# Fourteen 512-column weight products as three single-pass products of high and low parts

**Profile.** One profiled execution on the slowest core, in us unless ns is written; L12 is line 12 of the kernel. 1 busy time (PEld: TensorE's weight loads), 2 busy tenths in 40 slices (PEclk: granted clock), 3 DMA queues, 4 the chain that ended last, 5 costly groups with the idle time before them and its releaser, 6 DMA issues.

```text
span 310.5 us, 4982 instructions; the slowest of 8 cores (308.6 to 310.5 us)
## 1 busy us (share of the span) xinstructions
PE 293.3 (94%) x1651; PEld 215.4 (69%) x1651; DVE 210.6 (68%) x751; ACT 200.3 (65%) x428; POOL 91.2 (29%) x149
## 2 busy tenths in 40 slices
PE   8899999999998999989999999999989998999991
PEld 7776667667664444668568999867767866787781
DVE  0889976986576876741054656786556878899866
ACT  1667776569448886655375666675235379999850
POOL 0558987563100000320000011040022330285561
PEclk9999999999999999999999999999999999999998
DMA  6799900000000000000000000000000048400001
GB/s 187 184 324 313 342 2 1 1 0 2 0 0 0 0 2 2 0 0 2 0 0 0 2 0 1 2 1 0 2 1 0 2 100 200 109 2 2 1 3 68
DMA packets 4393, 14.43 MB, mean 46 GB/s; under 512 B 656, under 2 KB 1168, under 8 KB 3984
## 3 DMA queue, kind: packets, MB, share of 16 engines
q1 hardware_dynamic: 4368, 14.12, 16.1%
HBM read 10.45 MB, written 0.52 MB: 35 GB/s over the span
## 4 chain that ended last, share of the span: by engine, by line
PE 71%; ACT 12%; DVE 9%; DMA 2%; POOL 2%; issue 2%; POOLq 0%; DVEq 0%; ACTq 0%
PE PS L1544 9%; PE PS L1529 9%; PE PS L434 8%; PE PS L436 8%; PE PS L435 8%; PE PS L1604 8%; ACT SM L822 5%; ACT PT L834 4%; PE PS L499 3%; PE PS L450 3%; PE PS L1615 3%; PE PS L442 3%; DMA front<-in_front 2%; PE PS L1729 1%; PE PS L1474 1%
## 5 line engine op out<-in xcount | busy, mean ns | idle before, releaser
L380 POOL TENSOR_TENSOR AFFINE<-VE,MHALF 128x2 f32<-128x2 f32 (+3 forms) x36 | 32.2, 895 | 92.0 <-DVE NMEAN L372 46.3
L434 PE MATMUL PS<-mats,hnL 128*128 128x512 f32 x88 | 41.1, 467 | 3.2 <-DVE hnL L1190 2.9
L436 PE MATMUL PS<-mats,hnH 128*128 128x512 f32 x88 | 34.6, 393 | 0.0
L435 PE MATMUL PS<-mats,hnH 128*128 128x512 f32 x88 | 34.4, 391 | 0.0
L406 ACT ACTIVATE hn<-XR,AFFINE 128x128 f32<-128x128 f32 x56 | 23.1, 485 | 14.9 <-POOL AFFINE L393 14.8
L724 ACT ACTIVATE GA<-PS,GB 128x128 f32<-128x128 f32 (+3 forms) x72 | 25.6, 425 | 7.9 <-PE PS L1615 4.7
L1529 PE MATMUL PS<-aggS,W 128*128 128x512 f32 x64 | 30.0, 593 | 0.0
L499 PE MATMUL PS<-powers 128*128 128x512 f32 x96 | 28.5, 426 | 0.7 <-ACT powers L529 0.7
L1544 PE MATMUL PS<-hr,W 128*128 128x512 f32 x64 | 27.7, 593 | 0.2 <-ACT hr L682 0.2
L682 ACT ACTIVATE hr<-H,AFF 128x512 f32<-128x512 f32 x32 | 24.2, 805 | 3.1 <-PE PS L1544 2.6
L672 ACT ACTIVATE H<-PS,front 128x512 f32<-128x512 f32 x32 | 20.0, 676 | 8.4 <-PE PS L1529 8.4
(11 more groups left out here) (274 smaller groups left out, 625.9 us busy)
## 6 DMA issues: line engine op xcount, KB each, us to landing
XR<-in_x SPq DMA_DIRECT2D x7, 512.0 KB, 13.0
W<-in_blocks SPq DMA_DIRECT2D x1, 3008.0 KB, 24.5
powers<-qk SPq DMA_DIRECT2D x12, 128.0 KB, 2.4
mats<-qk SPq DMA_DIRECT2D x12, 128.0 KB, 2.4
front<-in_front SPq DMA_DIRECT2D x1, 1112.5 KB, 7.7
adjN<-in_adjN SPq DMA_DIRECT2D x1, 1024.0 KB, 11.9
ROW<-in_rows SPq DMA_DIRECT2D x1, 704.0 KB, 17.0
X<-in_x SPq DMA_DIRECT2D x1, 512.0 KB, 8.6
```

What stands on the lines that cost most here:

```text
L380: g.tensor_tensor(ln_of(RSTD, j), ln_of(VE, j), MHALF[:, 0:LN_TILES[j]], ALU.pow).then_inc(ln_rstd, 1)
L434: t.matmul(ps, low[:, m, :], matH[:, m, :], start=start and m == 0, stop=False)
L435: t.matmul(ps, high[:, m, :], matL[:, m, :], start=False, stop=False)
L436: last = t.matmul(ps, high[:, m, :], matH[:, m, :], start=False, stop=stop and m == NT - 1)
```

**Old kernel.**

| what | value |
|---|---|
| median of 3 runs | 312.35 us |
| the profiled execution's own time | 312.29 us |
| its span in the profile (slowest core) | 310.5 us |
| TensorE busy | 293.3 us (94%) |
| TensorE clock granted | 0.993 to 0.996 of full speed on the cores |
| VectorE busy | 210.6 us (68%) |
| ScalarE busy | 200.3 us (65%) |
| GpSimd busy | 91.2 us (29%) |
| chain of waits | TensorE 71%, ScalarE 12%, VectorE 9% |

**Computes.**

```python
# layer 1: two graph convolutions, then an LSTM over windows of p nodes
h = relu(adj @ (h @ Wg0 + bg0))
h = relu(adj @ (h @ Wg1 + bg1))
for p in (1, 2, 3, 4):                        # level p: windows of p nodes
    # per step: g = x_t @ Wih[p-1].T + h_t @ Whh[p-1].T + bias ; i, f, g, o gates
    h[:, last node of each window] = lstm_last(windows of p nodes of h)
# layer 2: two graph convolutions
g = relu(h @ w1_loop + adj @ (h @ w1_neigh) + b1)
g = relu(g @ w2_loop + adj @ (g @ w2_neigh) + b2)
x = x + (h + g) * 0.5
```

**Patch.** Seven weight blocks (Wg1, the three gates of Wih that level 1 uses, and w1_loop, w1_neigh and w2_loop of layer 2) are multiplied, for two graphs each, as high x low + low x high + high x high in float32r. GpSimd splits the weights once. ScalarE's copies out of PSUM write float32r, VectorE subtracts them from PSUM to give the low parts. The hidden state of layer 2 stays in float32 for another product and gets a second copy. The order of the products and of VectorE's vector iteration in layer 2 is changed, and `HB`, `IG` and `FC` are half as wide.

```diff
+SPLIT_RUNS = (("L1_Wg1", 5), ("L2_w1_loop", 3))
+        def split_product(ps, name, j, high, low, start=True, stop=True):
+            at = SPLIT_BLOCKS.index(BLOCKS[name][0] + j)
+            t.matmul(ps, w_halves[:, 0, at, :], low, start=start, stop=False)
+            t.matmul(ps, w_halves[:, 1, at, :], high, start=False, stop=False)
+            return t.matmul(ps, w_halves[:, 0, at, :], high, start=False, stop=stop)
...
 ScalarE, layer 1
-                        a.activation(aggS[:, k, :], bank(3 * k), ACT.Copy).then_inc(g_kept1, 1)
+                        a.activation(h1H[:, k, :], bank(3 * k), ACT.Copy).then_inc(g_kept1, 1)
...
-                        a.activation(HF[:, k, :], bank(3 * k + 1), ACT.Relu).then_inc(hf_ok, 1)
+                        a.activation(flat(zH[:, k]), bank(3 * k + 1), ACT.Relu).then_inc(hf_ok, 1)
...
 ScalarE, layer 2
-                        a.activation(aggS[:, k, :], bank(3 * k + 1), ACT.Copy).then_inc(own_kept, 1)
+                        a.activation(flat(zH[:, k]), bank(3 * k + 1), ACT.Copy).then_inc(own_kept, 1)
-                        a.activation(hF[:, k, :], bank(3 * k), ACT.Copy).then_inc(f_hF, 1)
+                        a.activation(h1H[:, k, :], bank(3 * k), ACT.Copy).then_inc(f_hF, 1)
...
                         a.activation(h1F[:, k, :], bank(3 * k + 2), ACT.Relu, bias=col("L2_b1")).then_inc(f_h1, 1)
+                        act.wait_ge(f_h1, 2 * k + 1)
+                        a.activation(flat(hnH[:, k]), h1F[:, k, :], ACT.Copy).then_inc(f_h1, 1)
...
 GpSimd, behind the first batch norm's power
+                pool.wait_ge(w_late, 16)
+                for i, (name, n) in enumerate(SPLIT_RUNS):
+                    source = W[:, BLOCKS[name][0]:BLOCKS[name][0] + n, :]
+                    g.tensor_copy(w_halves[:, 0, at:at + n, :], source).then_inc(w_split, 1)
+                    g.tensor_tensor(w_halves[:, 1, at:at + n, :], source, w_halves[:, 0, at:at + n, :].bitcast(F32), ALU.subtract).then_inc(w_split, 1)
...
 VectorE, layer 1
                         if k == 1:
+                            dve.wait_ge(g_kept1, 1)
+                            v.tensor_tensor(h1L[:, 0, :], bank(0), h1H[:, 0, :].bitcast(F32), ALU.subtract).then_inc(own_low, 1)
                             dve_block(dve, E_LN1[0] + NT)
+                    dve.wait_ge(g_kept1, OWN)
+                    v.tensor_tensor(h1L[:, 1, :], bank(3), h1H[:, 1, :].bitcast(F32), ALU.subtract).then_inc(own_low, 1)
+                    for k in range(OWN):
+                        dve.wait_ge(hf_ok, k + 1)
+                        v.scalar_tensor_tensor(flat(zL[:, k]), bank(3 * k + 1), 0.0, flat(zH[:, k].bitcast(F32)), ALU.max, ALU.subtract).then_inc(own_low, 1)
...
 VectorE, layer 2 (layer2_low: two subtractions from PSUM; h1_low_part: hnL = h1F - hnH)
+                    layer2_low(0)
                     vector_as_columns()
                     for k in range(OWN):
                         v.scalar_tensor_tensor(X[:, k], hn[:, k], 0.5, X[:, k], ALU.mult, ALU.add).then_inc(f_half, 1)
-                    vector_applied()
+                    layer2_low(1)
+                    vector_applied((0, 1))
+                    h1_low_part(0)
+                    vector_applied((2,))
+                    h1_low_part(1)
                     for k in range(OWN):
                         dve.wait_ge(f_zh, k + 1)
                         v.tensor_tensor(flat(zL[:, k]), bank(3 * k), flat(zH[:, k].bitcast(F32)), ALU.subtract).then_inc(f_zl, 1)
+                    vector_applied((3,))
...
 TensorE, layer 1
-                        t.matmul(bank(3 * k + 1), w("L1_Wg1"), aggS[:, k, :], start=False, stop=True).then_inc(g_w1, 1)
+                        split_product(bank(3 * k + 1), "L1_Wg1", 0, h1H[:, k, :], h1L[:, k, :], start=False).then_inc(g_w1, 1)
...
+                        for i, gate in enumerate(GATES[0]):
+                            split_product(gate_bank(k, n, gate), "L1_Wih", gate, flat(zH[:, k]), flat(zL[:, k])).then_inc(l_gate[k], 1)
...
 TensorE, layer 2
-                        t.matmul(bank(3 * k + 2), w("L2_w1_loop"), hF[:, k, :], start=True, stop=False)
-                        t.matmul(bank(3 * k + 2), w("L2_w1_neigh"), aggS[:, k, :], start=False, stop=True).then_inc(f_c1, 1)
+                        split_product(bank(3 * k + 2), "L2_w1_neigh", 0, flat(zH[:, k]), flat(zL[:, k]), stop=False)
+                        split_product(bank(3 * k + 2), "L2_w1_loop", 0, h1H[:, k, :], h1L[:, k, :], start=False).then_inc(f_c1, 1)
...
-                        t.matmul(bank(3 * k + 1), w("L2_w2_loop"), h1F[:, k, :], start=True, stop=False)
-                    pe.wait_ge(nd_ok, 1)
-                    t.matmul(bank(EIG[0])[:, 0:1], ones[:], num, start=True, stop=True).then_inc(nd_ps, 1)
+                        split_product(bank(3 * k + 1), "L2_w2_loop", 0, flat(hnH[:, k]), flat(hnL[:, k]), stop=False)
                     for k in range(OWN):
                         pe.wait_ge(f_zl, k + 1)
                         over_nodes_split(bank(3 * k + 1), zH[:, k], zL[:, k], start=False).then_inc(f_c2, 1)
+                        if k == 0:
+                            pe.wait_ge(nd_ok, 1)
+                            t.matmul(bank(EIG[0])[:, 0:1], ones[:], num, start=True, stop=True).then_inc(nd_ps, 1)
```

More of the change, by code:

```diff
@@ L47 @@
 EARLY_BLOCKS = 4
+SPLIT_RUNS = (("L1_Wg1", 5), ("L2_w1_loop", 3))
+SPLIT_BLOCKS = [BLOCKS[_name][0] + _j for _name, _n in SPLIT_RUNS for _j in range(_n)]
 HALF = NT // 2
@@ L201, in build @@
         with ExitStack() as late:
+            IG = sb("IG", [P, OWN, NODES // 2], where=late)
+            w_halves = sb("w_halves", [P, 2, len(SPLIT_BLOCKS), P], F32R, where=late)
             zH = sb("zH", [P, OWN, NT, D], F32R, where=late)
@@ L206, in build @@
             yaff = sb("yaff", [P, OWN, NODES], where=late)
-            HF = sb("HF", [P, OWN, NODES], where=late)
             LG = sb("LG", [P, OWN, NODES], where=late)
@@ L210, in build @@
             CC = sb("CC", [P, OWN, NODES], where=late)
-            HB = sb("HB", [P, OWN, NODES], where=late)
-            IG = sb("IG", [P, OWN, NODES], where=late)
-            FC = sb("FC", [P, OWN, NODES], where=late)
+            HB = sb("HB", [P, OWN, NODES // 2], where=late)
+            FC = sb("FC", [P, OWN, NODES // 2], where=late)
             TC = sb("TC", [P, OWN, NODES], where=late)
@@ L315, in build @@
         mask_ok, rank1_ok = sem("mask_ok"), sem("rank1_ok")
+        w_split, own_low = sem("w_split"), sem("own_low")
+        LOW_KEPT1, LOW_HF, LOW_L2, LOW_H1 = 0, OWN, 2 * OWN, 4 * OWN
         own_norm, own_hi, own_lo, own_agg, own_kept, rows_T, x_ok = (
@@ L920, in _ @@
                 g.tensor_tensor(bve[:, 0:2], bve[:, 0:2], MHALF[:, 0:2], ALU.pow).then_inc(bn_rstd, 1)
+                pool.wait_ge(w_late, 16)
+                at = 0
+                for i, (name, n) in enumerate(SPLIT_RUNS):
+                    source = W[:, BLOCKS[name][0]:BLOCKS[name][0] + n, :]
+                    g.tensor_copy(w_halves[:, 0, at:at + n, :], source).then_inc(w_split, 1)
+                    pool.wait_ge(w_split, 2 * i + 1)
+                    g.tensor_tensor(w_halves[:, 1, at:at + n, :], source, w_halves[:, 0, at:at + n, :].bitcast(F32), ALU.subtract).then_inc(w_split, 1)
+                    at += n
                 pool.wait_ge(bn_var, 2)
@@ L1275, in vector_as_columns, with vector_applied @@
                     v.tensor_copy(start_vec[:], eig_vec).then_inc(e_start, 1)
-                def vector_applied():
+                def vector_applied(parts):
                     dve.wait_ge(e_row, 1)
-                    for m in range(NT):
+                    for m in parts:
                         v.scalar_tensor_tensor(GA[:, 0, m, :], vec_row, 1.0, adjT[:, m, :], ALU.mult, ALU.mult, accum_out=applied[:, m:m + 1])
@@ L1282, in vector_applied, with layer2_low, h1_low_part @@
                                                       accum_out=eig_vec[:, m:m + 1])
-                    step(last)
-                    v.scalar_tensor_tensor(GA[:, 1, 1, 0:NT], applied, 1.0, eig_vec, ALU.mult, ALU.mult, accum_out=num).then_inc(nd_ok, 1)
+                    if NT - 1 in parts:
+                        step(last)
+                        v.scalar_tensor_tensor(GA[:, 1, 1, 0:NT], applied, 1.0, eig_vec, ALU.mult, ALU.mult, accum_out=num).then_inc(nd_ok, 1)
+                def layer2_low(k):
+                    dve.wait_ge(own_kept, OWN + k + 1)
+                    v.tensor_tensor(flat(zL[:, k]), bank(3 * k + 1), flat(zH[:, k].bitcast(F32)), ALU.subtract).then_inc(own_low, 1)
+                    dve.wait_ge(f_hF, k + 1)
+                    v.tensor_tensor(h1L[:, k, :], bank(3 * k), h1H[:, k, :].bitcast(F32), ALU.subtract).then_inc(own_low, 1)
+                def h1_low_part(k):
+                    dve.wait_ge(f_h1, 2 * k + 2)
+                    v.tensor_tensor(flat(hnL[:, k]), h1F[:, k, :], flat(hnH[:, k].bitcast(F32)), ALU.subtract).then_inc(own_low, 1)
```

(27 more changed lines are left out.)

**After the run.** Slower: a run takes 0.62% more time than it did.

The changed kernel is slower: a median of 314.7 us of 11 runs beside 312.28 us of the kernel before, and a ratio of 1.0062 (95% interval 1.0045 to 1.008), which is +1.9 us. The median lies a little above that ratio because it counts runs with a disturbed die, which the ratio leaves out.

A forecast was written before the change was run, and what follows sets the result against it. The prediction took TensorE to bound the kernel where the change acts. Of 2.4 us saved, layer 1 keeps about 1.1 us and layer 2 about 0.8 us: 312.35 - 1.9 = 310.4 us, range 309.2 to 312.5 us, 8 times in 10.

The forecast's parts named there:

- The split of the weights on GpSimd lies far ahead of its use.: GpSimd's preparation of the weight halves: claimed to come long before the products need them, with no time charged.
- 0.17 us a product: Fourteen products on TensorE: three single-pass products at 0.69 us replace one of 0.86 us, saving 2.4 us in all.
- the waits for low parts: Moving operands of the new products: each low part takes 0.69 us on VectorE behind a 0.60 us ScalarE copy, partly covered.
- 1.1 us for layer 1: Wg1 and input gate products of level 1: about 1.1 us of saving kept after waits for low parts.
- its main wait: Graph 1 of Wg1: copy ends at 151.53, low part near 152.3, so TensorE waits about 0.3 us.
- The 0.8 us for layer 2: Layer 2's products: about 0.8 us kept, last low part near 216.2, hidden state's two copies and two subtractions nearly hidden.
- ten exposed low parts, 318 us: All low parts uncovered: ten times 0.69 us plus two 0.60 us copies, 8.1 us against 2.4 us saved; slower by over 2%: 0.02.

**Why the prediction was wrong.**

**The main cause.** The kernel became 1.9 us slower instead of 1.9 us faster because GpSimd splits the weights at a moment when VectorE has the critical path. The split is four GpSimd operations, begun right behind GpSimd's power for the first batch norm. VectorE's next three operations, two columns each, turn that power into the scale that ScalarE and then TensorE wait for. Two of them were held until a GpSimd operation ended, 0.66 and 1.40 us instead of 0.16. The second pass of layer 0 started 1.73 us later, and during TensorE's idle time ahead of it, or within 1.2 us of its start, TensorE's clock fell to 1.2 GHz on six of eight cores: on the slowest, the pass took 30.80 us instead of 27.72. With one wait added, so that the split begins behind those three operations, the kernel took 310.09 us, 0.66% less than the kernel before. The split alone, added to the kernel before without any of the new products, made it 1.29% slower.

**The step that failed.** "The split of the weights on GpSimd lies far ahead of its use." That is true of its use: it ends near 98 us, and the first split product comes at 155 us. But the split was priced by its use alone, at nothing, and what VectorE does at that moment was left out. At this place it cost 4.0 us. The profile of the kernel before had what was needed: the chain of waits runs through GpSimd's power, three VectorE operations of 0.17 us each and ScalarE, and TensorE waits 0.17 us for them at the end. An operation put on GpSimd there has VectorE's work on the path beside it.

The Trainium skill has the rule, in "SBUF — State Buffer", section "Who interferes with whom": a VectorE instruction with two SBUF inputs contends with a GpSimd instruction that reads SBUF, and "Issue order, not op shape, decides who blocks." The traces agree: the operations held have two inputs in SBUF, they began 0.07 and 0.16 us behind GpSimd's and ended 0.01 and 0.02 us behind them, while VectorE's cast out of PSUM, begun with GpSimd's next cast, kept its 0.68 us. Two inputs in SBUF are not the only case: VectorE's casts of 128 x 128 from SBUF to SBUF, with one input and 0.22 us each before, took up to 1.02 us beside the split.

**The size of the loss.** In shares of the kernel before's time: the changed kernel with the split at its place 1.0062, with the split behind VectorE's three operations 0.9934. The place costs 1.28% or 4.0 us, the same as the split alone cost, within the interval. With the split at its place and eight products that nothing reads on TensorE in its idle time, the ratio was 0.9985 and the clock stayed at 1.00: the late start is 0.51% or 1.6 us of the loss, and the fall of the clock the other 0.77% or 2.4 us. These go by the ratios of all runs; in the trace of the changed kernel's slowest core it was 1.73 and 3.08 us.

**What held.** The saving was forecast as 0.17 us a product, 2.4 us over fourteen, less the waits for low parts, 1.9 us net. Three products of 0.23 us each replaced 0.86 us, the layers gained 1.02 and 1.01 us in the trace, and the kernel with the split behind VectorE's three operations is 2.0 us faster than the kernel before. The forecast of 1.1 us for layer 1 came out at 1.02 us, but with its main wait elsewhere. It was placed, at 0.3 us, ahead of graph 1's Wg1 product; there the low part ended at 156.38 us and the product began at 156.68, as TensorE runs graph 1's bias product first. The wait came at the first gate: TensorE could have begun at 157.48 us, at 0.23 us a product, and began at 157.74, when the low part had ended at 157.69. The 0.8 us for layer 2 was 0.2 us short, since no low part is late there: VectorE's two subtractions for the hidden state end before TensorE comes to them.

**The other side.** The strongest way to a slower kernel was named as ten exposed low parts, 318 us. The kernel did come out slower, but not by that: one low part was late, by 0.26 us. The chance of 0.96 for a change within 2% held; the range from 309.2 to 312.5 us did not.

**What to carry to other kernels.**

Preparatory work with much slack before its use still has a place in time, and on GpSimd the place is also one in VectorE's schedule: look up what VectorE does in those microseconds, and if it is on the chain of waits, let GpSimd wait for it. One wait turned this change from 0.6% slower to 0.7% faster. And price a short stall of TensorE ahead of a dense stretch at more than its length: here 1.7 us more of idle time cost up to 3.1 us more in the pass behind it.

**What the runs showed of the hardware.**

- The length of a held operation is GpSimd's, not its own: 256 elements (128 x 2) took 1.40 us beside a GpSimd subtraction of 128 x 640, and 0.16 us between two GpSimd operations.
- Nearly the same idle time on all cores ahead of the pass, 1.89 to 1.92 us, left cores 6 and 7 at full clock, five cores at a mean of 0.79 and one at 0.57 over eight microseconds. Which core fares how changes from run to run: the lowest mean clock of the whole execution, 0.987, was on core 4 in the profiled run, on core 6 in another and on cores 0 and 2 in a third. Since the time is that of the slowest core, the kernel pays for the worst of eight. With eight 128-column products in that idle time none of the eight fell.
